# Four graph layers on one core: the load phase reordered, a weight split in three, and another tail

## The chip, the cores and the metric

One core of one Trainium2 chip runs the kernel. The metric is the device time of one execution in microseconds (us), the median of the runs. The core's engines are TensorE (PE, with its weight loads as PEld), VectorE (DVE), ScalarE (ACT), GpSimd (POOL) and SyncE (SP). Each works through its own instruction list in order, and they meet at semaphores.

## The reference

There are 2048 nodes with 64 features, x, and a 2048 x 2048 matrix adj of zeros and ones. Four layers follow one another, each as `x = layernorm(x + layer(x))`:

```
L0: out = relu([X, (adj@X + X)/deg] @ W + b);  out / max(norm(out), 1e-12)
L1: tanh([X, t] @ W1 + b1) @ W2 + b2 + adj@(X@B.T) - rowsum(adj) * (X@B.T)
L2: w @ (X @ weight) + bias      (w: the last 100 neighbours of a row, halved from one to the next)
L3: x_proj = tanh(|x|) x/|x|;  s = adj @ x_proj;  log map: arctanh(|s|) s/|s|;  @ kernel + bias
```

## The kernel before, in words

**Loading.** adj comes as 16 blocks m of 1 MB. Each block is fetched by four DMAs, two issued by SP (`load_lower`) and two by ACT (`load_upper`), into one of eight slots: four in `stage`, four in `WT`, which is written with its real content only later. Block 8 and those after it reuse a slot, and wait until the block in it has been transposed. `transposes(m)` (lines 611 to 618) turns a block into bfloat16 columns of `AT` with two VectorE instructions. Below, T0 to T15 stand for these sixteen steps. Four blocks make a chunk e of 512 rows, the unit of all later work.

**Layer 0 beside the load.** Per chunk, TensorE counts neighbours (`counts`), adds up adj times x (`sum_cols`, `sum_block`), spreads the counts (`spread`), makes degrees (`degrees`) and multiplies with weights (`own_part`, `dense`). ScalarE copies each result out of PSUM (`take_counts`, `take_spread`, `take_sum`, `take_z`). VectorE and GpSimd do the rest of the layer. x itself is scaled and split into a high and a low half-precision part, `XP`. For that a maximum over all partitions is formed on GpSimd (line 354), and the low part is line 788. `xmean` (lines 776 and 777) feeds a centring on GpSimd.

**Chains for layer 2.** `chain(i)`, i = 0 to 15, needs the spread counts of chunk i // 4 and makes 1/16 of the weight matrix of layer 2. ScalarE's `take_step(i)` takes each in two pieces, and the two halves of `psC` are the only buffers for them.

**Layer 1** sums over `XP[:, 1]`, whose parts come chunk by chunk from VectorE (`split1`, `normalise`). Its hidden part is `transpose_x(1, e)` on TensorE, `take_xt` on ScalarE, `hidden(e)` on TensorE (line 1019, float32) and `take_hidden` on ScalarE. All four go through the one bank `psX`.

**Tail.** For layer 3, halves h of two chunks each go through `norm_in`, a power on GpSimd (`norm_root`), `log_in`, two logarithms on ScalarE (`take_logs`), `log_map`, the scaling of the rows (`project`, ScalarE), `add_projected`, `squares` (ScalarE), `variance`, the root on GpSimd (`var_root`), `normalise` and the stores.

The order of work on each engine is written out by hand at the end of each engine's block. `step(...)` makes an instruction wait for its own end before the next one of the same engine.

Of the kernel before, what the change touches and what calls it, by code (L numbers as in the profile page):

```python
# [44 lines left out]
def gnn_kernel(nc, x, adj, wpack, cpack, out):  # L45
# [12 lines left out]
    with ExitStack() as ctx:  # L58
# [19 lines left out]
        cnt = sb("cnt", [P, NR, NQ, QD], BF16)  # L78
        later = sb("later", [P, 2, CW], BF16)
# [28 lines left out]
        sumL, xtL, hid = stage[:, 0], stage[:, 2], stage[:, 3]  # L108
# [14 lines left out]
        h_bias_ready = sem("h_bias_ready")  # L123
        xmax_ready = sem("xmax_ready")
# [67 lines left out]

        def parts_count(l, e):
            return 1 if l == 0 else 2 + layer_chunk(l - 1, e)
# [15 lines left out]
        def z_bank(e):  # L210
            return (psN[:], psS[:])[e % 2]
# [4 lines left out]
        def dense_bank(l, e):  # L216
            if l == 0:
                return psH[:]
            return (psH[:], psH[:], psX[:], psH[:])[e] if l == 1 else (psH[:], psX[:], psC[:, 0], psC[:, 1])[e]
# [58 lines left out]
        def _(pool):  # L278
# [45 lines left out]
            def var_root(l, e):  # L324
                pool.wait_ge(var_ready, layer_chunk(l, e) + 1)
# [30 lines left out]
            nc.gpsimd.tensor_tensor(XB[:], X[:], per_node(xmean[:]), ALU.add).then_inc(xc_ready, 1)  # L356
            pool.wait_ge(own_weights_loaded, 16)
# [6 lines left out]
            for e in range(NE - 2):  # L364
# [3 lines left out]
                combine(e)  # L368
                var_root(0, e)
                scale_rows(e)  # L370
                weigh(e + 1)
# [21 lines left out]
            for e in range(NE):  # L393
                var_root(3, e)

        @block.scalar
        def _(act):
# [16 lines left out]
            def take_xt(l, e):  # L414
# [6 lines left out]
                scale = xs[:, 3:4] if l == 0 else SUM_SCALE[1]  # L421
# [38 lines left out]
            def take_hidden(e):  # L460
# [3 lines left out]
                nc.scalar.activation(hid[:, e], psX[:], ACT.Tanh, bias=W("h_bias")).then_inc(hid_taken, 1)  # L464

            def squares(l, e):
                act.wait_ge(dense_taken, layer_chunk(l, e) + 1)
# [36 lines left out]
            load_upper(7)  # L504
            take_counts(0)
            take_xt(0, 1)
            load_upper(8)
            take_spread(0)
            take_sum(0, 0)
            take_z(0)  # L510
            take_step(0)
            load_upper(9)
            take_xt(0, 2)
            take_z(1)
            load_upper(10)
            take_step(1)
            take_xt(0, 3)
            load_upper(11)
            take_z(2)
            take_z(3)  # L520
            take_counts(1)
            load_upper(12)
            take_step(2)
            load_upper(13)
            take_spread(1)
            take_step(3)
            load_upper(14)
            take_sum(0, 1)
            take_step(4)
            load_upper(15)  # L530
            take_step(5)
            take_counts(2)
            take_step(6)
            take_spread(2)
            take_step(7)
            take_sum(0, 2)
            take_step(8)
            take_xt(1, 0)
            take_step(9)
            take_hidden(0)  # L540
# [3 lines left out]
            take_step(10)  # L544
            take_xt(1, 1)
            take_step(11)
            take_hidden(1)
# [4 lines left out]
            take_step(14)  # L552
            take_sum(1, 0)
# [3 lines left out]
            take_step(15)  # L557
# [37 lines left out]
            project(3)  # L595
            squares(3, 2)
            squares(3, 3)
# [5 lines left out]
        def _(dve):  # L603
# [86 lines left out]
            def variance(l, e):  # L690
                i = layer_chunk(l, e)
                dve.wait_ge(square_ready, i - NE + 1)
# [6 lines left out]
            def normalise(l, e):  # L699
                i = layer_chunk(l, e)  # L700
# [43 lines left out]
            def log_in(h):  # L744
# [7 lines left out]
                step(nc.vector.scalar_tensor_tensor(p, p, 1.0, n, ALU.add, ALU.mult))  # L752

            def log_map(h):
                cs = chunk(2 * h, 2)
                p, g, q, w = series[:, cs], large[:, cs], inv[:, cs], gain[:, cs]
                dve.wait_ge(ln_ready, h + 1)
                step(nc.vector.tensor_tensor(w, logs[:, 0, cs], logs[:, 1, cs], ALU.subtract))
                step(nc.vector.scalar_tensor_tensor(w, w, 0.5, p, ALU.mult, ALU.subtract))
                step(nc.vector.tensor_tensor(w, w, g, ALU.mult))  # L760
                step(nc.vector.tensor_tensor(w, w, p, ALU.add))
                nc.vector.tensor_tensor(w, w, q, ALU.mult).then_inc(gain_ready, 1)
# [13 lines left out]
            step(nc.vector.tensor_reduce(xmean[:], X[:], AX_X, ALU.add))  # L776
# [99 lines left out]
        def _(pe):  # L876
# [188 lines left out]
            def spread_first():  # L1065
                spread(0)
# [166 lines left out]
```

## Time and profile before

| | us |
|---|---|
| median of 2 runs (163.85 to 163.96) | 163.91 |
| the profiled execution's own time | 160.71 |
| its span, first to last instruction | 158.9 |
| TensorE, VectorE, ScalarE, GpSimd busy | 112.4, 100.0, 69.5, 55.8 |

The profiled execution is one run of the program under the hardware profiler. Its rows give start and duration of each instruction in us from the start of the span, in brackets how long the engine had been idle before, and which engine, tile and line released it. Neighbouring instructions of one line are merged (x4, x16).

### The profile page before, as it was taken

To read this page: it belongs to the slowest core of one execution; us is meant where nothing else is said; L and a number is where in the kernel's file an instruction comes from. 1 tells how busy PE (TensorE), PEld (TensorE's weight loads), DVE (VectorE), ACT (ScalarE), POOL (GpSimd) and SP (SyncE) were. 2 spreads that over 40 slices of the span, in tenths; PEclk is the share of its full clock that TensorE was granted. 3 is DMA by queue.
4 is the path that set the end of the run, shared out by engine and by line. 5 is a ranking of instruction groups with operands and counts; after the bars stand their busy time and mean duration, and the time that the engine had idled before them with its cause. 6 is when DMAs were issued, how large, how long until landed. Compare 5 with 4: busy or idle time off the path is not lost.

```text
span 158.9 us, 3106 instructions
## 1 busy us (share of the span) xinstructions
PE 112.4 (71%) x1244; PEld 63.1 (40%) x1244; DVE 100.0 (63%) x227; ACT 69.5 (44%) x119; POOL 55.8 (35%) x67
## 2 busy tenths in 40 slices
PE   0000207996799789999699899999899899991000
PEld 0000105785333323456233557684456644570000
DVE  0064869569999799999962015436004988448860
ACT  0011021488068848936599852140233300367440
POOL 0000040033664763936523004426004480733290
PEclk9999999998579999999999999999999999999655
DMA  4999999999999990000000000000000000000006
GB/s 77 260 264 298 283 278 356 279 357 355 353 356 346 358 298 31 4 4 0 0 4 6 0 0 0 0 4 0 0 4 0 0 0 2 4 0 0 0 2 130
DMA packets 13951, 18.73 MB, mean 118 GB/s; under 512 B 5361, under 2 KB 5489, under 8 KB 13937
## 3 DMA queue, kind: packets, MB, share of 16 engines
q1 hardware_dynamic: 7584, 9.47, 20.8%
q10 hardware_dynamic: 6352, 9.05, 19.3%
q8 instruction: 10, 0.16, 0.5%
q14 instruction: 5, 0.03, 0.1%
HBM read 18.00 MB, written 0.52 MB: 117 GB/s over the span
## 4 chain that ended last, share of the span: by engine, by line
PE 49%; DVE 20%; DMA 10%; ACT 6%; POOL 5%; issue 4%; ACTq 3%; POOLq 1%; DVEq 0%
DMA stage<-adj 10%; PE psS L899 8%; PE psN L899 8%; PE psC L899 8%; PE psS L957 6%; DVE AT L618 5%; DVE AT L617 5%; ACT WT L448 3%; PE psC L994 3%; PE psX L1019 3%; POOL root L327 2%; POOL nroot L346 2%; ACTq L402 2%; PE psC L999 2%; PE psH L1049 2%
## 5 line engine op out<-in xcount | busy, mean ns | idle before, releaser
L448 ACT ACTIVATE WT<-psC 128x1024 int16<-128x1024 f32 x32 | 31.1, 1028 | 7.3 <-PE psC L999 7.3
L327 POOL TENSOR_TENSOR root<-var,power 128x4 f32<-128x4 f32 (+1 forms) x16 | 18.7, 1173 | 40.6 <-DVE var L697 19.0
L899 PE MATMUL psS<-AT,XP 128*128 128x512 bf16 x80 | 20.4, 386 | 0.0
L617 DVE STREAM_TRANSPOSE AT<-stage 128x1024 bf16<-128x1024 bf16 x10 | 13.2, 1316 | 11.2 <-DMA stage<-adj 11.2
L949 PE MATMUL psH<-AT,cb 128*32 128x256 bf16 (+3 forms) x96 | 5.8, 374 | 20.3 <-DVE AT L618 20.3
L618 DVE STREAM_TRANSPOSE AT<-stage 128x1024 bf16<-128x1024 bf16 x10 | 12.7, 1269 | 0.0
L340 POOL TENSOR_TENSOR XB<-X,weights 128x256 f32<-128x256 f32 x12 | 9.7, 820 | 7.2 <-DVE X L702 5.8
L899 PE MATMUL psN<-AT,XP 128*128 128x512 bf16 x48 | 11.9, 380 | 0.4 <-DVE XP L623 0.4
L713 DVE TENSOR_TENSOR t<-psH,XB 128x256 f32<-128x256 f32 x4 | 1.7, 425 | 16.4 <-PE psH L1050 9.0
L899 PEld LDWEIGHTS psS<-AT,XP 128*128 128x128 f16 x80 | 7.1, 98 | 10.7 <-issue 4.3
L949 PEld LDWEIGHTS psH<-AT,cb 128*32 128x32 bf16 x96 | 2.2, 106 | 22.9 <-DMA cb<-constants_packed 17.8
L994 PE MATMUL psC<-later,cb 32*32 32x512 bf16 x256 | 9.6, 398 | 0.6 <-ACT WT L448 0.6
L702 DVE TENSOR_TENSOR X<-t,root 128x256 f32<-128x256 f32 x14 | 6.5, 496 | 5.1 <-POOL root L327 5.1
L957 PE MATMUL psS<-AT,XP 128*128 128x256 bf16 (+2 forms) x64 | 9.4, 308 | 0.0
L999 PE MATMUL psC<-AT,cb 32*32 32x512 bf16 x256 | 9.4, 390 | 0.0
L310 POOL TENSOR_TENSOR Z<-Z,weights 128x256 f32<-128x256 f32 x4 | 3.1, 766 | 14.8 <-ACT Z L411 14.8
L617 DVE STREAM_TRANSPOSE AT<-WT 128x1024 bf16<-128x1024 bf16 x6 | 7.9, 1317 | 0.3 <-DMA WT<-adj 0.3
L468 ACT ACTIVATE v<-t 128x256 f32<-128x256 f32 x12 | 4.9, 420 | 7.3 <-DVE t L713 6.3
L899 PE MATMUL psC<-AT,XP 128*128 128x512 bf16 x32 | 7.7, 379 | 0.0
L618 DVE STREAM_TRANSPOSE AT<-WT 128x1024 bf16<-128x1024 bf16 x6 | 7.6, 1274 | 0.0
L926 PE MATMUL psX<-cb,XP 128*128 128x128 bf16 x32 | 3.3, 231 | 6.1 <-DVE XP L788 6.1
L899 PE MATMUL psC<-WT,XP 128*128 128x512 bf16 x32 | 7.6, 379 | 0.0
(166 smaller groups left out, 228.7 us busy)
## 6 DMA issues: line engine op xcount, KB each, us to landing
stage<-adj SPq DMA_DIRECT2D x20, 256.0 KB, 13.3
stage<-adj ACTq DMA_DIRECT2D x20, 256.0 KB, 10.6
WT<-adj ACTq DMA_DIRECT2D x12, 256.0 KB, 9.9
WT<-adj SPq DMA_DIRECT2D x12, 256.0 KB, 19.1
out<-X SPq DMA_DIRECT2D x6, 64.0 KB, 1.9
weights<-weights_packed SPq DMA_DIRECT2D x1, 353.5 KB, 17.1
cb<-constants_packed ACTq DMA_DIRECT2D x1, 264.2 KB, 12.8
X<-x SPq DMA_DIRECT2D x2, 128.0 KB, 7.4
```

The costliest lines, as they stand in the source:

```text
L327: nc.gpsimd.tensor_tensor(root[:, e, 0:n], var[:, e, 0:n], power[:, 0:n, 0:NR], ALU.pow).then_inc(root_ready, 1)
L340: nc.gpsimd.tensor_tensor(XB[:, chunk(e)], X[:, chunk(e)], per_feature(W(f"b{l}")), ALU.add).then_inc(xb_ready, 1)
L448: nc.scalar.activation(WT[:, e, tiles], psC[:, PAIRS * h:PAIRS * (h + 1)], ACT.Relu).then_inc(chain_taken, 1)
L468: nc.scalar.activation(v[:, chunk(e), 0:D], t[:, chunk(e)], ACT.Square, scale=0.125).then_inc(square_ready, 1)
L617: nc.vector.transpose(to[:, :, :, :, 0], halves[:, :, 0, :, :, 1])
L618: nc.vector.transpose(to[:, :, :, :, 1], halves[:, :, 1, :, :, 1]).then_inc(transposed, 1)
L702: nc.vector.tensor_tensor(X[:, chunk(e)], t[:, chunk(e)], per_node(root[:, e, 0]), ALU.mult).then_inc(x_ready, 1)
L899: ins = nc.tensor.matmul(sum_bank(l, e), XP[:, l % 2, c], matrix, start=(c == 0), stop=last)
L949: ins = nc.tensor.matmul(psH[QD * g:QD * (g + 1), cols], one, AT[:, NQ * g + k, e, cols], start=(k == 0), stop=(k == NR - 1))
L957: nc.tensor.matmul(psS[:, cols], XP[:, 0, c], AT[:, c, e, cols], start=(c == 0), stop=False)
L994: nc.tensor.matmul(psC[QD * g:QD * (g + 1), q], C("base")[rows, QD * c:QD * (c + 1)], later[rows, e % 2], start=True, stop=False)
L999: ins = nc.tensor.matmul(psC[QD * g:QD * (g + 1), q], C("own")[rows], AT[rows, NQ * m + g, e], start=False, stop=True)
```

## The change

**Start.** VectorE makes `xmean` after the scale, and the low part of `XP` ahead of T2 instead of behind it. TensorE makes all four `own_part` early and in turn through the one bank `psN`. `take_degrees(0)` goes behind T5.

**Load phase.** Chunks 1 and 2 are counted and summed in two halves of 256 columns, the first as soon as two blocks of the chunk are transposed. Chunks 0 and 1 put their `dense` result into `psN`. The places of chains, `take_degrees`, `sums0`, `add_own_part` and of ScalarE's load issues change with it. `hidden(0)` and `hidden(1)` are made before chunk 3, `sums(1, 0, group 1)` and `chain(10)` before the last block of chunk 3, and `chain(15)` right behind `chain(14)`.

**W1 parts.** GpSimd splits W1 into three bfloat16 parts (five instructions of 128 x 128). `xtL` becomes float16, unscaled, and `hidden` is three 16-bit products instead of one in float32. The scale goes into the Tanh.

**Tail.** TensorE finishes the sums of chunks 0 and 1 earlier. `log_in` takes over work from `log_map`, which keeps three steps behind the logarithm. The last chunk is scaled by VectorE (`project_last`), and finished ahead of chunk 2 (`finished`).

```
 DVE, start                                    DVE, load phase
     transposes(1)                                 transposes(8)
-    step(... tensor_reduce(xmean ...))       +    take_degrees(1)
-    ... xmean * -1/D -> xmean_ready                transposes(9)
     dve.wait_ge(xmax_all, 1)                 +    add_own_part(1)
     ... scale, reciprocal -> inverse_ready   +    relu0(1)
-    transposes(2)                                 variance0(0)
+    ... xmean, xmean_ready                        transposes(10)
     dve.wait_ge(high_ready, 1)                    split1(0)
     ... XP low part -> parts_ready           -    take_degrees(1), add_own_part(1), relu0(1)
+    transposes(2)                            +    sums0(1)
     transposes(3)                                 transposes(11)
     transposes(4)                            -    sums0(1)
+    transposes(5)                                 transposes(12)
     take_degrees(0)                          -    transposes(13)
-    transposes(5)                                 take_degrees(2)
                                                   variance0(1)
                                              +    transposes(13)
                                              +    add_own_part(2)
                                              +    split1(1)
                                                   transposes(14), transposes(15)
```

```
 PE, from block 10 on (new order)              ACT, same stretch (new order)
+    pe.wait_ge(transposed, 10)               +    take_xt(1, 0), take_counts(2), take_step(6)
+    counts(2, first)                         +    take_spread(2), take_sum(0, 2), take_step(7)
+    sum_cols(2, 0, 2)                        +    take_hidden(0), take_step(8), take_xt(1, 1)
+    chain(5)                                 +    take_step(9), take_hidden(1), take_step(10)
+    transpose_x(1, 0)                        +    take_counts(3), take_sum(0, 3), take_spread(3)
+    pe.wait_ge(transposed, 12)               +    take_step(11), take_step(12), take_xt(1, 2)
+    counts(2, second); chain(6)              +    take_step(13), take_hidden(2)
+    sum_cols(2, 2, 4, lambda: spread(2))     +    take_step(14), take_step(15), take_sum(1, 0)
+    degrees(2); chain(7); dense(0, 2)        +    take_xt(1, 3), take_sum(1, 1), take_hidden(3)
+    sums(1, 0, range(0, 1)); hidden(0)
+    chain(8); transpose_x(1, 1); chain(9); hidden(1)
     pe.wait_ge(transposed, NB - 1); counts(e, most); sum_cols(e, 0, 3)
+    sums(1, 0, range(1, 2)); chain(10)
     pe.wait_ge(transposed, NB); counts(e, rest); sum_cols(e, 3, 4); degrees(e); spread(e)
+    chain(11); dense(0, e); sums(1, 1, range(0, 2)); chain(12); transpose_x(1, 2)
     ...
     chain(14)
+    chain(15)
     sums(1, 0, late); add_own(1, 0); transpose_x(1, 3); sums(1, 1, late); add_own(1, 1); hidden(3); dense(1, 0)
-    chain(15)
```

```
 POOL, behind the centring of x
+            pool.wait_ge(weights_loaded, 16)
+            for k in range(3):
+                nc.gpsimd.tensor_copy(W1P[:, k], W("W1")).then_inc(w1_step, 1)
+                ...
+                    nc.gpsimd.tensor_tensor(W("W1"), W("W1"), W1P[:, k], ALU.subtract).then_inc(w1_step, 1)
 PE hidden(e)
-                nc.tensor.matmul(psX[:], W("W1"), xtL[:, e], start=True, stop=True)
+                for k in range(3):
+                    ins = nc.tensor.matmul(psX[:], W1P[:, k], xtL[:, e], start=(k == 0), stop=(k == 2))
 PE, layer 3
+            for g in range(2): for e in every: sums(3, e, range(g, g + 1))
+            sums(3, 0, group 2); sums(3, 1, group 2); sums(3, 0, late); sums(3, 1, late); sums(3, 2, group 2)
+            dense(3, 0); dense(3, 1); sums(3, 2, late); sums(3, 3, range(2, 4)); dense(3, 2); dense(3, 3)
 DVE log_in, log_map, end
+                step(nc.vector.tensor_tensor(p, p, q, ALU.mult))
+                step(nc.vector.scalar_tensor_tensor(p, large[:, cs], 1.0, p, ALU.subtract, ALU.mult))
+                step(nc.vector.scalar_tensor_tensor(q, q, 0.5, large[:, cs], ALU.mult, ALU.mult))
                 step(nc.vector.tensor_tensor(w, logs[:, 0, cs], logs[:, 1, cs], ALU.subtract))
-                ... four steps
+                step(nc.vector.tensor_tensor(w, w, q, ALU.mult))
+                nc.vector.tensor_tensor(w, w, p, ALU.subtract).then_inc(gain_ready, 1)
+            def project_last():   # rows of the last chunk * gain, then + XB
+            project_last(); add_projected(2); variance(3, 3); normalise(3, 0); normalise(3, 1)
+            variance(3, 2); normalise(3, 3); normalise(3, 2)
 POOL, end
-            for e in range(NE):
+            for e in (0, 1, 3, 2):
                 var_root(3, e)
```

## Rows read from the trace of the kernel before

**Rows 1.** Busy time by stage: each engine's us (instructions), TensorE clock, DMA share, GB/s.
```profile
36.30:69.70 33.40, 28.98 (x408) 12.97 (x407) 32.18 (x49) 23.08 (x30) 19.87 (x26) 0.90 0.74 244
69.70:92.94 23.24, 21.50 (x322) 11.18 (x321) 13.22 (x36) 15.72 (x21) 7.36 (x8) 1.00 0.01 2
```

**Rows 2.** Timeline of VectorE, 20 to 37 us.
```profile
21.26 1.32 DVE L617 STREAM_TRANSPOSE AT<-stage 128x1024 bf16<-128x1024 bf16 x1 [1.67 <-DMA stage<-adj]
...
23.65 1.24 DVE L788 SCALAR_TENSOR_TENSOR XP<-X,xs,XP 128x1024 f16<-128x1024 f32 x1
...
28.84 1.28 DVE L618 STREAM_TRANSPOSE AT<-WT 128x1024 bf16<-128x1024 bf16 x1
32.94 0.16 DVE L629 TENSOR_SCALAR degp<-psH 128x4 f32<-128x4 f32 x1 [2.82 <-PE psH L979]
...
36.30 1.33 DVE L617 STREAM_TRANSPOSE AT<-WT 128x1024 bf16<-128x1024 bf16 x1
```

**Rows 3.** One DMA issue each, under way at 9.5 and 27.0 us; last column: landing.
```profile
WT<-adj ACTq DMA_DIRECT2D x1, 256.0 KB, 22.0
...
WT<-adj ACTq DMA_DIRECT2D x1, 256.0 KB, 11.6
```

**Rows 4.** Timeline of TensorE, 56 to 58 us.
```profile
56.36 1.05 PE L949 MATMUL psH<-AT,cb 128*32 128x512 bf16 x16 [1.40 <-DVE AT L618]
```

**Rows 5.** TensorE alone by stretch: busy us (instructions), granted clock, DMA share, GB/s.
```profile
37.30:38.90 1.60, 0.23 (x3) 0.99 1.08 366
38.95:45.70 6.75, 5.66 (x59) 0.50 1.06 354
```

**Rows 6.** Timeline of GpSimd, 52 to 55 us.
```profile
52.71 1.04 POOL L332 TENSOR_TENSOR diag<-cb,ndeg 128x512 f16<-128x512 bf16 x1
...
54.45 0.61 POOL L289 TENSOR_TENSOR X<-v 128x256 f32<-128x256 f32 x1
```

**Rows 7.** Timeline of TensorE, 67 to 75 us.
```profile
67.77 0.83 PE L949 MATMUL psH<-AT,cb 128*32 128x384 bf16 x16
...
72.70 0.24 PE L979 MATMUL psX<-cb,cnt 128*128 128x1 bf16 x4
...
73.97 0.46 PE L994 MATMUL psC<-later,cb 32*32 32x512 bf16 x16
74.20 0.45 PE L999 MATMUL psC<-AT,cb 32*32 32x512 bf16 x16
```

**Rows 8.** Timeline of VectorE, 68 to 85 us.
```profile
68.49 1.26 DVE L618 STREAM_TRANSPOSE AT<-stage 128x1024 bf16<-128x1024 bf16 x1
...
72.98 0.16 DVE L629 TENSOR_SCALAR degp<-psX 128x4 f32<-128x4 f32 x1
...
84.08 0.42 DVE L623 SCALAR_TENSOR_TENSOR XP<-X,XP 128x256 f16<-128x256 f32 x1
```

**Rows 9.** Timelines of ScalarE and TensorE, 86 to 93 us.
```profile
86.50 1.94 ACT L448 ACTIVATE WT<-psC 128x1024 int16<-128x1024 f32 x2 [0.33 <-PE psC L999]
...
89.48 1.12 PE L1019 MATMUL psX<-stage,weights 128*128 128x512 f32 x2 [0.49 <-ACT stage L422]
...
92.87 3.63 PE L899 MATMUL psN<-AT,XP 128*128 128x512 bf16 x16
```

**Rows 10.** Timeline of all engines, 139 to 159 us.
```profile
139.44 1.05 PE L1054 MATMUL psX<-weights,stage 128*128 128x128 f32 x8
...
142.01 1.28 ACT L491 ACT_TABLE_LOAD   x1
...
143.67 0.21 ACT L491 ACTIVATE logs<-norm 128x8 f32<-128x8 f32 x1 [0.38 <-DVE norm L748]
...
145.21 0.68 DVE L736 TENSOR_REDUCE n<-v 128x8 f32<-128x512 f32 x1
...
154.03 2.87 SPq L245 DMA_DIRECT2D out<-X  x6
154.91 0.42 DVE L702 TENSOR_TENSOR X<-t,root 128x256 f32<-128x256 f32 x1 [0.56 <-POOL root L327]
```

More of the change, by code:

```diff
@@ L531, in _ @@
             take_step(5)
+            take_xt(1, 0)
             take_counts(2)
@@ L534, in _ @@
             take_spread(2)
+            take_sum(0, 2)
             take_step(7)
-            take_sum(0, 2)
+            take_hidden(0)
             take_step(8)
-            take_xt(1, 0)
+            take_xt(1, 1)
             take_step(9)
-            take_hidden(0)
+            take_hidden(1)
+            take_step(10)
             take_counts(3)
@@ L803, in _ @@
             transposes(8)
+            take_degrees(1)
             transposes(9)
+            add_own_part(1)
+            relu0(1)
             variance0(0)
@@ L807, in _ @@
             split1(0)
-            take_degrees(1)
-            add_own_part(1)
-            relu0(1)
+            sums0(1)
             transposes(11)
-            sums0(1)
             transposes(12)
-            transposes(13)
             take_degrees(2)
             variance0(1)
+            transposes(13)
+            add_own_part(2)
+            split1(1)
             transposes(14)
-            split1(1)
-            add_own_part(2)
             transposes(15)
@@ L867, in _ @@
             variance(3, 1)
+            project_last()
             add_projected(2)
-            add_projected(3)
+            variance(3, 3)
+            normalise(3, 0)
+            normalise(3, 1)
             variance(3, 2)
-            variance(3, 3)
-            for e in range(NE):
-                normalise(3, e)
+            normalise(3, 3)
+            normalise(3, 2)
         @block.tensor
@@ new lines, in _ @@
+            counts(1, first)
+            pe.wait_ge(sum_taken, 1)
+            sum_cols(1, 0, 2)
+            chain(2)
+            pe.wait_ge(transposed, 8)
+            counts(1, second)
+            sum_cols(1, 2, 4, lambda: spread(1))
+            degrees(1)
+            chain(3)
+            dense(0, 1)
+            chain(4)
+            pe.wait_ge(transposed, 10)
+            counts(2, first)
+            pe.wait_ge(sum_taken, 2)
+            sum_cols(2, 0, 2)
+            chain(5)
+            transpose_x(1, 0)
@@ L1109, in _ @@
+            pe.wait_ge(transposed, 12)
+            counts(2, second)
+            chain(6)
+            sum_cols(2, 2, 4, lambda: spread(2))
+            degrees(2)
+            chain(7)
+            dense(0, 2)
+            sums(1, 0, range(0, 1))
+            hidden(0)
+            chain(8)
+            transpose_x(1, 1)
+            chain(9)
+            hidden(1)
             e = NE - 1
@@ L1113, in _ @@
             sum_cols(e, 0, 3)
+            sums(1, 0, range(1, 2))
+            chain(10)
             pe.wait_ge(transposed, NB)
@@ L1118, in _ @@
             spread(e)
-            sums(1, 0, range(1, 2))
-            chain(10)
+            chain(11)
             dense(0, e)
-            transpose_x(1, 1)
-            hidden(1)
-            chain(11)
             sums(1, 1, range(0, 2))
```

174 lines of the change are left out of this document (81 added, 93 removed).

## The prediction

> **What bounds the kernel now.** I read the page first, then the busy time by stage, then the timelines of the stages that the change touches, and last the DMA issues. From 36.3 to 69.7 us VectorE is busy 32.2 of 33.4 us: the sixteen transpositions of the load, T0 to T15, and small work between them set the pace, and TensorE follows. From 69.7 to 92.94 TensorE is busy 21.5 of 23.2 us, and layer 1 begins its long unbroken sums at 92.87 [rows 1, 9]. From there to the tail nothing that the change touches holds TensorE up but the order of layer 3, so a gain in the load must show as an earlier start of those sums. The tail, from 142 on, is a chain of small steps over VectorE, GpSimd and ScalarE [rows 10]. So two numbers decide: where the sums of layer 1 begin, and how long the tail takes.
>
> **The start of VectorE.** It waits 1.67 us for T2's block and 2.82 us for the first degrees [rows 2]. The change fills the first wait with the low part (1.24 us) and puts T5 into the second. T4 ends at 30.1. The last quarter of T5's block was under way at 9.5 and took 22.0 us, so it lands by 31.5 [rows 2, 3]. T5 then begins between 30.1 and 31.5, takes 2.4 us (from 21.26 to 23.65 for both instructions of a T), and degrees and bias follow at an estimated 1.0 (eight instructions, of 0.16 to 0.3 us with their gaps). T6 begins between 33.5 and 34.9, where it began at 36.30. I take 34.2, a **lead of 2.1 us**. The next blocks should be there: the last quarter of T7's was issued at 27 and landed 11.6 us later, at 38.6 [rows 3], and ScalarE now issues it some four us sooner. T6 and T7 would need theirs at 34.2 and 37.4.
>
> **VectorE from T6 to T15.** The instructions are the same, 32.2 us of work [rows 1]. Two new waits appear. `sums0(1)` moves from behind T11 to right behind `split1(0)`. It needs squares from GpSimd, which come behind the diagonals and the residual: 2.35 us from 52.71 to 55.06 [rows 6], against some 1.3 us of work on VectorE. The wait is about 1.0. `take_degrees(2)` moves to right behind T12, and TensorE may start on that half chunk only when T11 is done. Counts, a chain, sums with the spread, and degrees cost an estimated 3.3 us: half of 1.05, 0.6, half of 3.63, and 0.4 [rows 4, 9]. T12 covers 2.4 of it, so the wait is 0.9. T15 ends at 34.2 + 32.2 + 1.0 + 0.9 = 68.3, against 69.75 now [rows 8]. The lead has shrunk to 1.4 us.
>
> **The clock.** TensorE stood idle for most of 37.3 to 38.9, and from 38.95 to 45.7 it was granted 0.50, that is 1.2 instead of 2.4 GHz [rows 5]. In the new order TensorE ends `chain(5)` near 50, makes one transposition of x at 51.4, and has nothing until T11 ends near 55.7. If the clock falls there, the 3.3 us become 6.6 at half speed all the way; I put half of that, 1.7, on `take_degrees(2)`'s wait, and T15 ends at 70.0. The Trainium skill says the same of such kernels (TensorE: Matmul & The Clock Gate, section "HAM oscillation — how this bites in real kernels"): bursts of products that wait long for data are paid at the low clock, burst by burst. By it alone the front would stand at its upper end, which is +1.5 us. The row agrees for one gap; before the counts at 56.36 TensorE stood idle too, 1.40 us, and they ran at full clock, 1.05 us [rows 4].
>
> **From T14 to the degrees of chunk 3.** Now the counts begin at 67.77 and the degrees end at 72.9, 5.1 us [rows 7]. In the new order ScalarE sets when TensorE reaches them: from `chain(6)`, near 57.1, on it has steps 6 to 8 (5.8 us), four copies or hidden parts (an estimated 0.7 each, from the 0.97 of a piece of twice the size) and 0.5 of waits, so `take_xt(1, 1)` ends at 66.2 and the second hidden product at 66.9 (68.0 with a fallen clock). Between the counts and the degrees stand four more sums (0.9, a quarter of 3.63) and `chain(10)` (0.6) [rows 7, 9]. On ScalarE `take_step(10)`, 1.94 us, comes ahead of `take_counts(3)`, which `degrees` waits for, and about 0.85 of it is not covered by TensorE's own work. The degrees end at 66.9 + 5.1 + 1.5 + 0.85 = **74.3**, or 75.5 with the clock fallen. They were ready at 72.9.
>
> **To the start of layer 1.** From `take_degrees(3)` at 72.98 to the last part at 84.4 VectorE works 11.4 us without a pause, and the parts of chunk 2 come 7.3 us into it [rows 8]. They come at 81.6 (82.8). From there ScalarE sets the pace: `take_xt` 0.5, then steps 13, 14 and, new in this place, 15 at 1.94 each, the hidden part 0.65, two copies 1.0, and 0.85 in which it waits for TensorE's transposition and chain 13, together 8.8: 90.4 (91.6). The last hidden product (0.65; below) and `dense(1, 0)` follow; the latter and chain 15 fill the 2.4 us from 90.5 to 92.87 now, so it takes 1.8 [rows 7, 9]. The sums begin at 92.9 (94.1), and since part of the longer waits is rounded down I lay them at **92.9 to 94.4, 0 to +1.5 us** against 92.87. **I take +0.6**, a little nearer the full clock: of two gaps in these rows one made the clock fall.
>
> **W1 in parts.** A hidden product takes 1.05 to 1.12 us [rows 9]. Three products of 512 columns take 0.65 at the 3.63 / 16 = 0.22 of the sums. Four times 0.4 is 1.6 us of TensorE, but three of the four lie in stretches where TensorE waits for ScalarE, and the fourth is in the sum above. The five instructions on GpSimd, bounded by 0.2 and 0.61 us each (a row of twice the size), are 1 to 3 us behind the centring, and end near 27, before the first `add_bias` has its input; they cost nothing. If that cover were gone, VectorE's first `add_own_part` would wait as long.
>
> **The tail.** TensorE makes 13 groups of sums ahead of the second `dense` where it made 15: it ends 1.7 us sooner than 140.5. The norm would be ready at 142.0. But the table load sits behind the last `take_sum`, whose time does not move: it starts at 142.0 and ends at 143.3 [rows 10]. The logarithms begin at 143.3 instead of 143.67. From them to the reduction of the second half it takes 1.54 us now, which is 0.3 for two logarithms and six steps of 0.2. Three steps are left, so the reduction starts at 144.2, **1.0 us** sooner than 145.21. In the second half `log_in` has three steps more and `log_map` two fewer (+0.2), the scaling by VectorE replaces half of `project`, and four roots of 1.0 queue on GpSimd: the last `normalise` starts near 154.4 instead of 154.91. The stores gain more. SP issues six of them one after the other from 154.03 for 2.87 us, so the last goes out at 156.4. With chunks 0 and 1 normalised before the roots of the others, the first four are issued from 152.9 on, and the last two follow at 154.8 and 155.3. The tail gains **1.1 us**; its bounds are 0.5 (the last `normalise` alone) and 1.6 (all of TensorE's lead).
>
> For the table load the Trainium skill states a dearer rule (ScalarE: Activation LUTs, section "What ACT_TABLE_LOAD costs"): 1283 ns for the load and 1380 ns for a drain, 2.66 us in all. By it the logarithms could not begin before 144.7 and the tail would lose 0.3 us. The trace disagrees: the logarithm of the kernel before began 1.66 us after the load's start, released by the norm and not by the table.
>
> **Sum.** +0.6 - 1.1 = -0.5 us. Against the profiled execution's 160.71 that is 160.2. The two runs shown have a median of 163.91, 3.2 us above it, and I carry the difference over: **163.4 us**.
>
> **Rivals.** (1) *The lead comes through.* If neither new wait of VectorE appears, its 2.1 us lead and 0.5 of TensorE's saving reach layer 1, and the time is 163.9 - 2.5 - 1.1 = 160.3. For it: VectorE is the engine of rows 1 with no slack, and it loses two waits of 4.5 us in all. Against it: the longer way to the degrees of chunk 3. (2) *The clock falls twice.* TensorE also stands idle from 37.9 to 39.9, between `chain(2)` and T7. If it falls there too, the degrees of chunk 1 come near 45.0, and `take_degrees(1)`, now right behind T8 at 43.7, waits 1.3 us with every transposition behind it. The front is then +1.5 + 1.3 and the time 165.6, **slower than before**. It decides at whether VectorE stands idle ahead of `take_degrees(1)`. (3) *The tail does not gain*, because the logarithms start no sooner: +0.6 + 0.3 gives 164.8.
>
> **Chances.** The forecast 0.55, rival 1 0.20, rival 2 0.15, rival 3 0.10. About 2%, or 3.3 us, is what can be told from no change, so faster means under 160.6 and slower over 167.2. Most of rival 1 and a little of the forecast's spread is faster, 0.18; a part of rival 2 with further waits is slower, 0.05; the rest, 0.77, is within. The range takes in rivals 1 to 3: 160.3 to 165.7.
>
> **What would show it.** Right: T6 near 34.2, a wait of about 1 us ahead of `sums0(1)` and of 1 to 3 us ahead of `take_degrees(2)`, the degrees of chunk 3 later than 72.9, the sums of layer 1 within 92.9 and 94.4, a granted clock of 0.50 somewhere between 52 and 60, the first logarithm near 143.3 plus that shift, and SP's last stores no longer queued behind the first four. Wrong: VectorE without those waits, T15's end before 67.5, or the sums of layer 1 before 92.

## The result: slower, and the profile after

The changed kernel takes **167.58 us** (median; 164.86 to 169.52) where the kernel before takes 163.31 (159.15 to 164.73): a ratio of **1.042, interval 1.029 to 1.055**. Ratios here compare only the executions within about 1.5% of the quickest of their kernel, for this pair five of the changed kernel and two of the kernel before, so 1.042 is not the ratio of the medians, which is 1.026. The forecast was 163.4 and its range ended at 165.7, so it was wrong. The same kernel measured again in another series (below, `e5`) gave 1.061 [1.051, 1.070].

The profiled execution took 168.71 us, its span is 166.9. It lies 8.0 us above the profiled execution before (160.71), while the medians lie 4.3 apart, so the 9.06 us below are the loss of this pair of executions and more than the typical one.

Medians of the kernel before differ between series (160.39 to 163.31), so kernels of different series are compared here by their ratios, and events by their place in each span. The third column is the text on record, the last is the second profile of the changed kernel:

| event, us | before | forecast | after | again |
|---|---|---|---|---|
| T6 begins | 36.30 | 34.2 | 35.86 | 35.88 |
| wait ahead of `take_degrees(1)` | none | none (rival 2: 1.3) | 3.57 | 2.07 |
| wait ahead of `take_degrees(2)` | none | 0.9 to 2.6 | 3.26 | 2.60 |
| T15 ends | 69.75 | 68.3 to 70.0 | 75.73 | 73.56 |
| `take_degrees(3)` | 72.98 | 74.3 to 75.5 | 81.38 | 79.20 |
| sums of layer 1 begin | 92.87 | 92.9 to 94.4 | 101.93 | 102.53 |
| from there to the end | 66.0 | 64.9 | 65.0 | 65.0 |

The loss lies ahead of layer 1: the sums begin 9.06 us later, and the tail gives 1.0 back. The 9.06 are -0.44 at T6, +6.42 from T6 to the end of T15, and +3.08 from there to the sums. Against the lower end of the forecast, 92.9, the sums are 9.03 us late: 1.66 at T6, 5.77 from there to the end of T15, -0.35 from there to `take_degrees(3)`, and 1.95 from there to the sums.

The same two stretches of the kernel after, in the columns of [rows 1]:

```profile
36.30:69.70 33.40, 26.11 (x429) 14.63 (x429) 26.12 (x41) 20.11 (x24) 17.23 (x24) 0.80 0.79 243
69.70:92.94 23.24, 17.30 (x280) 8.16 (x273) 18.73 (x41) 13.77 (x18) 8.08 (x9) 0.93 0.01 2
```

VectorE, busy 32.18 us of the first stretch before, is now busy 26.12. It no longer sets the pace; it waits. Its timeline in the kernel after (start, duration, in brackets the idle time before and what ended it), at T6 and from T8 on, answers to [rows 2, 8]:

```profile
35.86 1.32 DVE L630 STREAM_TRANSPOSE AT<-WT 128x1024 bf16<-128x1024 bf16 x1
...
43.75 1.31 DVE L631 STREAM_TRANSPOSE AT<-stage 128x1024 bf16<-128x1024 bf16 x1
48.63 0.16 DVE L642 TENSOR_SCALAR degp<-psX 128x4 f32<-128x4 f32 x1 [3.57 <-PE psX L1002]
...
61.30 1.30 DVE L631 STREAM_TRANSPOSE AT<-WT 128x1024 bf16<-128x1024 bf16 x1
65.86 0.16 DVE L642 TENSOR_SCALAR degp<-psX 128x4 f32<-128x4 f32 x1 [3.26 <-PE psX L1002]
...
74.45 1.28 DVE L631 STREAM_TRANSPOSE AT<-stage 128x1024 bf16<-128x1024 bf16 x1
...
81.38 0.16 DVE L642 TENSOR_SCALAR degp<-psX 128x4 f32<-128x4 f32 x1 [2.42 <-PE psX L1002]
```

Each bracket stands ahead of a `take_degrees`, and TensorE's degrees end it. 3.57 and 3.26 make 6.83, and the stretch from T6 to T15 grew by 6.42. TensorE in the kernel after, the products ahead of those degrees; it answers to [rows 4, 5]:

```profile
37.01 0.41 PE L1017 MATMUL psC<-later,cb 32*32 32x512 bf16 x8 [0.77 <-ACT WT L461]
...
39.88 3.59 PE L978 MATMUL psS<-AT,XP 128*128 128x256 bf16 x16
...
47.14 0.39 PE L989 MATMUL psH<-cnt,cb 128*128 128x512 bf16 x1 [1.01 <-ACT cnt L439]
...
52.51 1.92 PE L978 MATMUL psS<-AT,XP 128*128 128x256 bf16 x16
...
56.70 0.38 PE L945 MATMUL psX<-cb,XP 128*128 128x128 bf16 x4 [1.55 <-DVE XP L636]
60.24 1.04 PE L970 MATMUL psH<-AT,cb 128*32 128x256 bf16 x16 [3.16 <-DVE AT L631]
...
62.26 1.89 PE L978 MATMUL psS<-AT,XP 128*128 128x256 bf16 x8
```

The same sixteen products of 256 columns take 3.59 us at 39.88 and 1.92 at 52.51. The granted clock was 0.50 from 38.9 to 43.4 us and 1.00 from 52 to 56. TensorE alone by stretch, busy us (instructions), granted clock, DMA share, GB/s:

```profile
34.00:46.00 12.00, 10.94 (x171) 0.72 1.06 349
46.00:58.00 12.00, 8.04 (x159) 1.00 1.06 322
58.00:70.00 12.00, 9.40 (x150) 0.72 0.27 74
70.00:82.00 12.00, 9.53 (x180) 1.00 0.01 3
82.00:94.00 12.00, 8.79 (x127) 0.86 0.01 2
```

Before, these five read 0.72, then 1.00 four times. So chunk 1 met the low clock before the change too ([rows 5]); but there `take_degrees(1)` came only at 51.51, and VectorE waited for nothing. What is new in that place is the wait behind the slow products. After, the clock falls to 1.2 GHz three times: behind 0.77 and 0.29 us of waits near 37, behind waits of 1.55 and 3.16 us up to the end of T11, and behind 2.89 us before layer 1. The first two of these falls in the columns of [rows 1]:

```profile
35.00:37.00 2.00, 1.24 (x24) 0.97 (x8) 1.96 (x5) 1.07 (x2) 1.76 (x3) 1.00 1.04 347
37.20:38.90 1.70, 1.41 (x32) 0.15 (x16) 1.67 (x4) 1.59 (x2) 0.72 (x2) 0.59 1.06 347
...
58.00:61.00 3.00, 0.76 (x16) 0.46 (x16) 3.00 (x3) 0.00 (x0) 2.77 (x4) 0.50 0.96 249
```

The clock is also seen from one execution to the next: of the changed kernel's twelve recorded executions the quickest (164.86 us) has the highest mean granted clock, 0.948, and the others have 0.918 to 0.928. TensorE and ScalarE in the last place, which answers to [rows 9]:

```profile
88.81 0.59 PE L945 MATMUL psX<-cb,XP 128*128 128x128 bf16 x4 [2.89 <-DVE XP L636]
89.19 1.91 PE L918 MATMUL psN<-AT,XP 128*128 128x512 bf16 x4
...
97.11 1.04 PE L918 MATMUL psN<-AT,XP 128*128 128x512 bf16 x4
...
99.55 0.82 PE L1044 MATMUL psX<-stage,W1P 128*128 128x512 f16 x3
...
101.93 3.62 PE L918 MATMUL psN<-AT,XP 128*128 128x512 bf16 x16
```

```profile
89.43 0.60 ACT L435 ACTIVATE stage<-psX 128x512 f16<-128x512 f32 x1 [1.56 <-PE psX L945]
92.15 1.94 ACT L461 ACTIVATE WT<-psC 128x1024 int16<-128x1024 f32 x2 [2.12 <-PE psC L1022]
...
94.55 3.78 ACT L461 ACTIVATE WT<-psC 128x1024 int16<-128x1024 f32 x4
```

Four sums take 1.91 us where they take 1.04 at full clock, ScalarE waits 2.12 us for chain 13 behind them, and then makes steps 14 and 15 in one row of 3.78 us. The tail of the kernel after answers to [rows 10]:

```profile
151.27 1.28 ACT L505 ACT_TABLE_LOAD   x1
152.57 0.21 ACT L505 ACTIVATE logs<-norm 128x8 f32<-128x8 f32 x1
...
161.79 2.89 SPq L251 DMA_DIRECT2D out<-X  x6
...
163.28 0.42 DVE L714 TENSOR_TENSOR X<-t,root 128x256 f32<-128x256 f32 x1 [0.55 <-POOL root L333]
```

Measured from the start of layer 1's sums, the last `normalise` comes at 61.35 us (62.04 before), and SP ends its stores at 62.75 (64.03).

### The profile page after: what moved, and what is told of

Same layout as the page of the kernel before. It is cut to its first block, busy times and chain, and to the rows that moved or that the text cites. A ratio compares the mean times of both kernels' runs of the same rounds, so it can differ in the third digit from the quotient of the medians.

```text
span 166.9 us, 3247 instructions
## 1 busy us (share of the span) xinstructions
PE 115.3 (69%) x1312; PEld 68.6 (41%) x1312; DVE 101.6 (61%) x230; ACT 69.8 (42%) x115; POOL 57.6 (34%) x72
## 4 chain that ended last, share of the span: by engine, by line
PE 43%; DVE 27%; ACT 9%; DMA 8%; POOL 4%; issue 4%; ACTq 3%; POOLq 1%; DVEq 0%
PE psS L978 9%; DMA stage<-adj 8%; PE psN L918 7%; PE psS L918 5%; PE psC L918 5%; ACT WT L461 5%; DVE AT L630 4%; DVE AT L631 4%; POOL root L333 3%; ACTq L415 2%; PE psN L956 2%; DVE XP L636 2%; PE psH L970 2%; PE psC L1017 2%; PE psH L1077 2%
## 5 line engine op out<-in xcount | busy, mean ns | idle before, releaser
L970 PE MATMUL psH<-AT,cb 128*32 128x256 bf16 (+2 forms) x128 | 6.2, 327 | 22.8 <-DVE AT L631 22.8
L978 PE MATMUL psS<-AT,XP 128*128 128x256 bf16 (+2 forms) x128 | 20.5, 321 | 0.0
L978 PEld LDWEIGHTS psS<-AT,XP 128*128 128x128 f16 x128 | 13.5, 115 | 6.2 <-issue 2.3
L970 PEld LDWEIGHTS psH<-AT,cb 128*32 128x32 bf16 x128 | 3.0, 107 | 26.3 <-DMA cb<-constants_packed 19.3
L918 PE MATMUL psN<-AT,XP 128*128 128x512 bf16 x48 | 12.8, 401 | 0.6 <-DVE XP L636 0.4
L918 PE MATMUL psS<-AT,XP 128*128 128x512 bf16 x48 | 11.5, 379 | 0.0
L945 PE MATMUL psX<-cb,XP 128*128 128x128 bf16 x32 | 3.8, 252 | 7.8 <-DVE XP L636 5.8
L322 POOL TENSOR_TENSOR Z<-Z,degp 128x256 f32<-128x256 f32 x4 | 2.6, 642 | 18.3 <-DVE ndeg L644 18.3
## 6 DMA issues: line engine op xcount, KB each, us to landing
WT<-adj SPq DMA_DIRECT2D x12, 256.0 KB, 18.6
```

Source lines behind the costliest of these rows:

```text
L918: ins = nc.tensor.matmul(sum_bank(l, e), XP[:, l % 2, c], matrix, start=(c == 0), stop=last)
L970: ins = nc.tensor.matmul(psH[QD * g:QD * (g + 1), cols], one, AT[:, NQ * g + k, e, cols], start=(k == 0), stop=(k == NR - 1))
L978: nc.tensor.matmul(psS[:, cols], XP[:, 0, c], AT[:, c, e, cols], start=(c == 0), stop=False)
```

## The experiments

**Theory:** TensorE's new order has gaps that lower its clock, and `take_degrees(1)` and `(2)`, now right behind T8 and T12, make VectorE wait out the slow products. **Rivals:** ScalarE's order delays the degrees (counts behind a step) and layer 1 (step 15 ahead of its sums) whatever the clock does; or the new start, or W1 in parts, costs the time. The first four ran in one series, the next four in a second, the last four in a third; the medians of the kernel before in these series are 162.97, 161.43 and 160.39 us. `chain15` is short for the place of chain 15 and its step. The last two columns are from one profiled execution of each kernel, and so is the clock, given for 34 to 46, 46 to 58, 58 to 70 and 82 to 94 us.

| kernel | median, us | ratio to before, interval | clock by stretch | waits ahead of `take_degrees` 1, 2, 3 | T6, `take_degrees(3)`, sums at |
|---|---|---|---|---|---|
| e1_degrees_later | 165.62 | 1.036, 1.022 to 1.050 | 1.00, 0.69, 0.88, 0.86 | 0, 1.28, 4.44 | 34.05, 76.67, 97.11 |
| e2_filler | 163.25 | 1.016, 1.002 to 1.031 | 1.00, 1.00, 1.00, 0.86 | 0.92, 1.40, 2.42 | 34.56, 75.52, 95.97 |
| e3_counts_first | 162.72 | 1.018, 1.003 to 1.032 | 0.72, 0.86, 1.00, 0.86 | 2.14, 1.19, 1.14 | 34.06, 74.76, 95.67 |
| e4_tail_alone | 160.19 | **0.985**, 0.977 to 0.992 | 0.72, 1.00, 1.00, 1.00 | 0, 0, 0 | 36.51, 73.20, 93.09 |
| e5_changed_again | 168.40 | 1.061, 1.051 to 1.070 | 0.86, 1.00, 0.86, 0.72 | 2.07, 2.60, 2.42 | 35.88, 79.20, 102.53 |
| e6_counts_chain15 | 161.26 | 1.012, 0.983 to 1.040 | 0.72, 0.86, 1.00, 0.86 | 2.02, 1.21, 1.14 | 33.84, 74.39, 93.99 |
| e7_all_three | 161.95 | 1.002, 0.993 to 1.011 | 1.00, 0.72, 0.99, 1.00 | 0, 4.80, 1.14 | 34.81, 76.91, 95.13 |
| e8_tail_w1 | 160.99 | none | 0.85, 0.87, 1.00, 1.00 | 0, 0, 0 | 38.45, 75.42, 94.18 |
| e9_chain15_back | 163.68 | 1.018, 1.010 to 1.025 | 1.00, 0.92, 0.94, 0.86 | 0.51, 2.71, 2.42 | 34.56, 76.53, 95.6 |
| e10_counts1_first | 163.80 | 1.020, 1.013 to 1.028 | 0.72, 0.86, 1.00, 0.86 | 1.79, 1.21, 2.42 | 34.28, 75.91, 96.39 |
| e11_tail_start | 160.07 | 0.998, 0.993 to 1.004 | 1.00, 0.94, 0.78, 1.00 | 0, 0.35, 1.36 | 36.15, 76.61, 96.5 |
| e12_orders | 162.64 | 1.013, 1.007 to 1.018 | 0.72, 0.86, 1.00, 0.86 | 0, 0, 2.99 | 34.36, 74.77, 94.4 |

In `e9`, `e11` and `e12` the first product of the sums is missing from the trace, and its place is the next one's less the 0.22 us between these products. Three things hold over the whole table. From the sums to the end every profile with the new tail takes 65.0 us, so what differs lies ahead of them. No reordered load brings the sums back to the 92.87 of the kernel before. And T6 begins 1.0 to 2.0 us sooner in the eight kernels edited from the changed one than in its own two profiles, though none of their edits explains that; so a part of what each of them wins in its profile is not its edit's.

**e1_degrees_later**: VectorE takes the degrees later, the rest as changed.

```
-            take_degrees(1)
             transposes(9)
+            take_degrees(1)
...
+            transposes(13)
             take_degrees(2)
             variance0(1)
-            transposes(13)
+            transposes(14)
             add_own_part(2)
             split1(1)
-            transposes(14)
```

> The changed kernel with take_degrees(1) behind T9 instead of T8, and take_degrees(2) behind T13 instead of T12 (T14 then comes ahead of add_own_part(2) and split1(1)). Theory A (the two moved take_degrees hold the whole load: VectorE stands idle 3.57 and 3.26 us ahead of them in the changed kernel): both waits shrink by the 2.4 us of a transposition, T15 ends 4 to 5 us sooner than 75.7, and the time falls from 167.6 to about 163.5. Rival B (TensorE is late anyway, at half clock, and what VectorE gains it gives back waiting further on): T15 ends at most 1.5 us sooner, time 166 to 167.5.

The first wait is gone and the second is 1.28: 5.6 us less. But VectorE then stands 4.44 us ahead of `take_degrees(3)` instead of 2.42, and the sums begin only 4.8 us sooner in the profile, 1.8 of which T6 had already. The time is 165.62 us, between what the two theories said. Other places for `take_degrees` do not win the loss back.

**e2_filler**: idle products into a free bank fill three of TensorE's gaps.

```
+            filler(4)
             chain(1)
...
             chain(2)
+            filler(6)
...
             transpose_x(1, 0)
+            pe.wait_ge(xt_taken, NE + 1)
+            filler(12)
```

> The changed kernel with idle products on TensorE, written into the free bank psX and read by nobody: 4 of 512 columns ahead of chain(1), 6 behind chain(2), 12 behind transpose_x(1, 0). Theory B (the clock that falls in the gaps makes the degrees late): the granted clock stays at 1.00 from 30 to 65 us, the waits ahead of take_degrees(1) and take_degrees(2) shrink from 3.57 and 3.26 to under 1.5 us each, T15 ends near 71, time about 163. Theory A alone (the places are wrong at any clock): waits over 2.5 us stay, time 166 or more. If the added products do not hold the clock, the trace shows 0.50 again and the run says nothing about either.

TensorE by stretch in this kernel, columns as above:

```profile
34.00:46.00 12.00, 11.62 (x193) 1.00 1.06 358
46.00:58.00 12.00, 9.37 (x170) 1.00 1.05 358
58.00:70.00 12.00, 10.52 (x167) 1.00 0.03 12
70.00:82.00 12.00, 8.62 (x164) 1.00 0.01 1
```

Its VectorE:

```profile
44.64 0.16 DVE L642 TENSOR_SCALAR degp<-psX 128x4 f32<-128x4 f32 x1 [0.92 <-PE psX L1002]
...
60.01 0.16 DVE L642 TENSOR_SCALAR degp<-psX 128x4 f32<-128x4 f32 x1 [1.40 <-PE psX L1002]
```

With idle products as the only edit, the clock holds and the two waits shrink from 6.83 to 2.32 us. The time is 163.25 us. The added work costs less than the clock that it keeps. With the clock held the second wait, 1.40, lies between the forecast's two values for it. Before layer 1, where no products were added, the clock still fell (0.86 in 82 to 94).

The table agrees. Among the eight kernels that keep VectorE's changed order (the kernel after, `e2`, `e3`, `e5`, `e6`, `e7`, `e9`, `e10`) the first wait is 0 to 0.92 us where the clock was 1.00 in 34 to 46, and 1.79 to 3.57 where it was 0.72 or 0.86. The second is 1.19 to 1.40 where it was 1.00 in 58 to 70, and 2.60 to 3.26 where it was 0.72 to 0.94; only `e7` stands apart, for the reason given there.

**e3_counts_first**: ScalarE copies counts ahead of the step.

```
-            take_step(2)
...
+            take_step(2)        # behind take_counts(1)
...
-            take_step(10)
...
+            take_step(10)       # behind take_counts(3)
```

> The changed kernel with ScalarE's take_counts(1) ahead of take_step(2), and take_counts(3) ahead of take_step(10). Theory C (the copies of the counts stand behind pieces of a chain, and TensorE waits 1.01 and 1.11 us for them, VectorE 2.42 us for the degrees of chunk 3): both waits of TensorE go, the degrees of chunk 1 and 3 come about 1 us sooner each, time 165.5. Rival: less than 0.5 us is gained, because the half clock or the moved take_degrees set the pace: 167 or more.

```profile
45.38 0.16 DVE L642 TENSOR_SCALAR degp<-psX 128x4 f32<-128x4 f32 x1 [2.14 <-PE psX L1002]
...
74.76 0.16 DVE L642 TENSOR_SCALAR degp<-psX 128x4 f32<-128x4 f32 x1 [1.14 <-PE psX L1002]
```

At the same granted clock as in the kernel after, 0.72, the first wait falls from 3.57 to 2.14. The second falls to 1.19, but there, as in `e6` and `e10`, the clock was at 1.00 and not at 0.72, and why the edit should have moved it is not shown. Among the kernels that leave VectorE's order as changed, the third is 1.14 wherever `take_counts(3)` stands ahead of step 10 (this kernel, `e6`, `e7`) and 2.42 wherever it stands behind (the kernel after, `e2`, `e5`, `e9`, `e10`): 1.28 us for that one place. So ScalarE's order is a second cause beside the clock. The time, 162.72 us, is below what either theory expected, and the 1.8 us that T6 came sooner are a part of it.

**e4_tail_alone**: the kernel before with the tail's edits and nothing else.

```
+            project_last()
             add_projected(2)
-            add_projected(3)
+            variance(3, 3)
+            normalise(3, 0)
+            normalise(3, 1)
             variance(3, 2)
-            variance(3, 3)
-            for e in range(NE):
-                normalise(3, e)
+            normalise(3, 3)
+            normalise(3, 2)
```

> The kernel before with the new tail alone (order of layer 3 on TensorE, three steps behind the logarithm, the last chunk scaled by VectorE, its root first). The prediction's step: from the start of layer 1's long sums to the end 1.1 us less (the changed kernel shows 65.0 against 66.0), so the time is 1.1 us under that of the kernel before. Rival: the tail gains nothing without the load's shift, difference within 0.3 us.

```profile
142.45 1.28 ACT L494 ACT_TABLE_LOAD   x1
143.74 0.21 ACT L494 ACTIVATE logs<-norm 128x8 f32<-128x8 f32 x1
...
152.97 2.91 SPq L248 DMA_DIRECT2D out<-X  x6
```

Its sums of layer 1 begin at 93.09 and its span is 158.1: 65.0 us for the tail, as in the kernel after. It is the one version whose interval lies wholly below 1, 160.19 against 162.97 us. The trace accounts for 1.0 us of that; what gave the rest is not shown.

**e5_changed_again**: the changed kernel without an edit, as the control of its series.

> The changed kernel unchanged, beside the next three on the same chip, as their control: 167.6 as on record. Theory B (the clock) says more: its executions differ with where the clock fell, so a trace with fewer or shorter stretches at 0.50 between 30 and 65 us has shorter waits ahead of take_degrees(1) and take_degrees(2) and a shorter span. Rival: the waits stay at 3.57 and 3.26 us whatever the clock did.

It is slow again, with the falls of the clock in the same places but not equally deep. TensorE before its layer 1:

```profile
86.63 0.59 PE L945 MATMUL psX<-cb,XP 128*128 128x128 bf16 x4 [2.89 <-DVE XP L636]
87.01 1.91 PE L918 MATMUL psN<-AT,XP 128*128 128x512 bf16 x4
...
89.89 1.46 PE L1044 MATMUL psX<-stage,W1P 128*128 128x512 f16 x3
```

Here the hidden product ran slow too (1.46 us, 0.83 in the kernel after). From `take_degrees(3)` to the sums it takes 23.33 us, in the kernel after 20.55. So a smaller loss on VectorE was made up for by a larger one behind it.

**e6_counts_chain15**: as e3, and chain 15 and its step back in the old place.

```
             chain(14)
-            chain(15)
             sums(1, 0, late); add_own(1, 0); ...
             hidden(3); dense(1, 0)
+            chain(15)
```

> The kernel with the counts first (take_counts(1) ahead of take_step(2), take_counts(3) ahead of take_step(10)), and chain(15) back behind dense(1, 0), take_step(15) back behind take_hidden(3). The counts alone gave 162.7. Theory D (step 15 in front of the last copies of layer 1 costs one step of ScalarE, 1.94 us, between the last parts and the sums of layer 1): 161.0. Rival: those copies wait for the parts anyway, 162.5.

From `take_degrees(3)` to layer 1's first `add_residual` it takes 19.17 us, in `e3`, which differs only in chain 15, 21.18. But chain 15 now stands between that and the sums. Up to the sums it is 19.60 against 20.91: **1.3 us** for that place. The time, 161.26 us, lies near theory D's 161.0, but the interval holds 1 and is wide.

**e7_all_three**: e6 with the fillers of e2, and eight more ahead of `transpose_x(1, 2)`.

> The changed kernel with everything that the runs name: the idle products that hold the clock (and 8 more ahead of transpose_x(1, 2)), the counts first, and chain(15) back. If clock, counts and chain 15 are the whole loss, T15 ends near 69, the degrees of chunk 3 come near 73 and the sums of layer 1 begin at 92 to 93 as before the change, and the time is the 160.2 of the tail alone, or 1 us less. Rival: the reordered load is slower in itself, and 2 us or more are left: 162 to 163.

```profile
54.80 4.42 PE L1095 MATMUL psX<-AT,cb 128*128 128x512 bf16 x12 [2.17 <-ACT stage L435]
59.15 0.62 PE L970 MATMUL psH<-AT,cb 128*32 128x256 bf16 x16
```

The time, 161.95 us, is that of the rival, and the gains do not add up. In the profiled execution the twelve fillers ran while the clock was low (0.72 in this stretch) and took 4.42 us (2.76 in `e2`); T11 had ended at 55.53, so the counts began some 3.6 us late, and VectorE waited 4.80 for the degrees. A filler that starts too late is itself the delay. That is shown for this execution, whose mean clock was 0.948; the four quickest of the ten, 158.90 to 160.55 us, had 0.957 to 0.971 and were not traced. The fillers ahead of `transpose_x(1, 2)` did what they were for: the clock is 1.00 in 82 to 94, and from `take_degrees(3)` to the sums it takes 18.22 us, in `e6`, with 0.86 there, 19.60.

**e8_tail_w1**: e4 with W1 in parts, in the old order of work.

```
 (e4)
+                nc.gpsimd.tensor_copy(W1P[:, k], W("W1")) ...
-                nc.tensor.matmul(psX[:], W("W1"), xtL[:, e], start=True, stop=True)
+                    ins = nc.tensor.matmul(psX[:], W1P[:, k], xtL[:, e], start=(k == 0), stop=(k == 2))
```

> The kernel before with the new tail and the W1 parts, and its own load order. The prediction's step: of the four hidden products only the last is on the path, so 0.4 us under the tail alone (160.2): 159.8. Rival E: all four count, 1.6 us: 158.6. Rival F: the five instructions on GpSimd hold up layer 0 and the time is over 160.5.

160.99 us (157.84 to 162.23) against the 161.43 of the kernel before; the tail alone was not in this series. From `take_degrees(3)` to the first `add_residual` it takes 18.33 us, 1.1 less than in `e4` (19.46); but its T6 began at 38.45 against 36.51. The time is over rival F's 160.5, but its cause is not there: GpSimd ended the parts at 27.93 and then stood idle until 35.57, when ScalarE's copy released it. W1 in parts isn't the loss; that it gains anything in the time isn't shown.

**e9_chain15_back** (chain 15 alone put back) and **e10_counts1_first** (step 2 behind `take_counts(1)` alone) split e6 into smaller edits.

> The changed kernel with chain(15) back behind dense(1, 0) and take_step(15) back behind take_hidden(3), nothing else. Theory D (the step of ScalarE in front of layer 1's last copies, with the products behind it at half clock in the changed kernel): 2.0 to 3.5 us less than the changed kernel's 168, so 164.5 to 166; VectorE's waits ahead of take_degrees stay. Rival: within 0.7 us of 168.

> The changed kernel with take_counts(1) alone ahead of take_step(2); take_counts(3) stays behind take_step(10). Both together gave 162.7. If chunk 1 is what matters (everything behind it is late), 163.5 to 165; if chunk 3 is (2.42 us ahead of the degrees, and the clock falling after it), 166 to 167.5.

Either edit alone brings the ratio from the changed kernel's 1.042 and 1.061 to about 1.02, and all of `e6` together to 1.012. For `e10` that is what was expected if chunk 1 is what matters. In `e9` the clock held from 34 to 46, and the first wait was

```profile
44.21 0.16 DVE L642 TENSOR_SCALAR degp<-psX 128x4 f32<-128x4 f32 x1 [0.51 <-PE psX L1002]
```

although its edit lies some 40 us later; that VectorE's waits would stay was expected and did not come. So more than the 1.3 us of chain 15's place changed with it, and by what isn't settled.

**e11_tail_start**: e4 with the new start (`xmean` behind the scale, the low part ahead of T2, `take_degrees(0)` behind T5).

```
 (e4)
-            step(... tensor_reduce(xmean ...)) ...   # ahead of the scale
+            step(... tensor_reduce(xmean ...)) ...   # behind it
-            transposes(2)
             ... XP low part
+            transposes(2)
...
-            take_degrees(0)
             transposes(5)
+            take_degrees(0)
```

> The kernel before with the new tail and the new start of VectorE alone (low part ahead of T2, take_degrees(0) behind T5); TensorE's order and everything from T6 on stay. The prediction's step: T6 begins at 34.2 and not at 36.3, and without the moved take_degrees nothing holds VectorE behind it, so T15 ends 1.5 to 2 us sooner and the time is 158.2 to 158.7 (tail alone 160.2). Rival: TensorE, which is busy without a gap from 56 on, takes the lead back, within 0.5 us of 160.2.

The time, 160.07 us against 160.39, is the rival's, and the new start brings nothing that can be told. The tail's gain is still in the profile: from layer 1's first `add_residual`, at 96.07, to the end it takes 65.4 us, as in `e4` (before: 66.5). So what is lost is lost ahead of layer 1. There T6 begins at 36.15, so no lead is left, TensorE's clock is 0.78 in 58 to 70, where `e4` has 1.00, and `take_degrees(3)` waits 1.36 us. But the profiled execution, 163.41 us, is the slowest of the ten, and these rows do not say where the others lose.

**e12_orders**: e1 and e6 together, no fillers.

> The changed kernel with its three places mended: take_degrees(1) behind T9 and take_degrees(2) behind T13, the counts first, chain(15) back; no idle products. The last two alone gave 161.3. Theory A says that VectorE's remaining waits (2.02 and 1.21 us) go, T15 ends near 68 and the time is 159 to 160, under both kernels. Rival B: split1(1) comes later by the move, TensorE waits for it, and the time is 161 or more, as e1 gave back half of what it won.

The first two waits are gone, the third is 2.99, and the ratio is that of `e6`; the time, 162.64 us, is the rival's. Another order of `take_degrees` does not recover the front.

## Why the prediction was wrong, step by step

**The step that failed is "The clock".** The prediction let the clock fall in one gap, put half of its price on one wait, 1.7 us, and took less than half of it (+0.6 at the front). It fell in three places, and VectorE paid in two. Ahead of `take_degrees(1)`: 3.59 us instead of 1.92 for the sums, 1.04 instead of 0.62 for the counts, 2.1 us in all. Ahead of `take_degrees(2)`, between 60.24 and 65.63: 0.42 for the counts, 0.47 for chain 6, and 1.3 for the sums and the spread (1.89, 0.63 and 1.26 instead of 1.05, 0.38 and 1.05), 2.2 us in all. `e2` puts the clock back and 4.5 us of the waits go. Rival 2 named the right place to look at, idle time ahead of `take_degrees(1)`, and its sign came, but it priced it at 1.3 us and had a chance of 0.15. One fall was read from [rows 5], and a gap of 1.40 us without a fall from [rows 4] was taken as evidence against others. The Trainium skill's rule that the prediction weighed (TensorE: Matmul & The Clock Gate, section "HAM oscillation — how this bites in real kernels"), low clock burst by burst, fits two of the three falls, behind waits of 3.16 and 2.89 us; the first came behind waits of 0.77 and 0.29 only. +1.5 us for it was too little, since the sum counted one burst.

**A term left out: ScalarE's order ahead of the degrees of chunk 1.** `take_counts(1)` stands behind step 2, and TensorE waits 1.01 us for it at 47.14. In `e3`, `e6` and `e10`, where `take_counts(1)` stands ahead of that step, the first wait is 1.79 to 2.14 at the clock at which it was 3.57. The prediction priced this order for chunk 3 alone.

**A term too small: the way from `take_degrees(3)` to layer 1.** It was 18.6 in the forecast, and 20.55 and 23.33 in the two profiles. The 8.8 us from the parts of chunk 2 to the last hidden product were 10.9 (88.67 to 99.55). The term that was too small is ScalarE's waiting: 0.85 was taken, and it waited 0.76 us for the transposition and 2.12 for chain 13, 2.9 in all, with TensorE at the low clock. `e7` against `e6` prices that clock at 1.4 us, and `e6` against `e3` the place of chain 15 at 1.3; the forecast's sum had the latter in it, as a step of 1.94, and the former not.

**The lead** was forecast at 2.1 us and was 0.44 and 0.42 in the two profiles of the changed kernel. T4 began at 28.71 and 28.36 where 27.61 was the basis, and T5's block ended the wait ahead of it only at 31.71 and 31.26. VectorE then waited another 0.39 and 0.86 us for the first degrees. In the eight kernels edited from the changed one T6 began between 33.84 and 34.81, so the lead moves by up to 2 us from one execution to another, mostly with the blocks' landing. That is less than the waits, but not nothing beside what the edits recover.

**What held.** The wait ahead of `take_degrees(2)`, the granted clock of 0.50 between 58 and 61, and late degrees of chunk 3 with a wait of 2.42 us (by the forecast 2.8: 74.3 less T15's end at 68.3 and 3.2 us of work behind it) came where they were placed, the first of them larger than forecast. The wait of 1.0 forecast ahead of `sums0(1)` did not appear: VectorE's work hid GpSimd's chain. W1's split cost nothing on GpSimd:

```profile
24.30 0.29 POOL L365 CAST W1P<-weights 128x128 bf16<-128x128 f32 x1
...
26.03 0.29 POOL L365 CAST W1P<-weights 128x128 bf16<-128x128 f32 x1
28.70 0.73 POOL L316 TENSOR_TENSOR Z<-Z,weights 128x256 f32<-128x256 f32 x1 [2.38 <-ACT Z L424]
```

**The tail** was forecast at -1.1 us and measured -1.0, in the changed kernel and alone in `e4`, and in the way it was described: the table load ends at 152.55, and the logarithm starts 0.02 us later. The dearer rule of the Trainium skill (ScalarE: Activation LUTs, section "What ACT_TABLE_LOAD costs") has a drain of 1380 ns there; the trace shows none.

**What stays open.** The effects overlap: `e2`, `e3`, `e9` and `e10` each recover 2 to 4.5 points of the ratio, and their combinations reach 1.00 to 1.01 and no more, where the tail alone reaches 0.985. What keeps the reordered load behind is therefore explained only in part. Why T6 began sooner in every edited kernel is not shown, nor how much of each ratio that is. Why a late edit (`e9`) also moved where the clock fell early on was not found; landing times differ from execution to execution, and with them TensorE's waits, behind which the falls came here. Nor is it shown what `e11` loses ahead of layer 1 in its usual executions.

## What to carry to other kernels

When an order of work leaves gaps on TensorE, price the work behind every gap at both levels of the clock, and ask of each wait put ahead of the pacing engine's next job what it costs at the lower one: here VectorE had no slack and took on two such waits for a lead that was worth less. Products that fill a gap can pay for themselves, but here they did so only where they ran at the high clock and ended about when the real work became ready. And measure independent parts alone: the tail's edit by itself (0.985) was the best kernel, and the bundle hid it. Measure the unedited kernel often enough, too: here executions of one order of work differ by as much as the edits win.

## What the runs showed of the hardware that was not expected

- Waits as short as 0.77 and 0.29 us, ahead of a chain's products, preceded a fall of the granted clock (1.00 in 35 to 37 us, 0.59 in 37.2 to 38.9); a wait of 1.40 us in the kernel before did not [rows 4].
- Whether the clock falls in one place differs between executions of one order of work: 0.72 and 0.86 in 34 to 46 in two profiles of the changed kernel, and 1.00 in `e9`, whose order is the same up to there.
- The kernel before spreads by 159.15 to 164.73 us over ten executions, more than the tail's whole gain, so no two single times could show it: the interval over several executions and the profiles' 65.0 against 66.0 us did.
